# The masked row maximum: initial value from the left half instead of a separate merge, and a new order of the pieces

**Profiler page.** How to read it: one execution, slowest core, us unless ns; L and a number is a source line. 1 busy time by engine, 2 the same in 40 slices (tenths; PEclk the granted TensorE clock), 3 DMA queues, 4 the chain that set the end, 5 groups by cost and what they waited for, 6 DMA issues and landing times. The chain is left out here.

```text
span 695.4 us, 17363 instructions
## 1 busy us (share of the span) xinstructions
PE 563.9 (81%) x5898; PEld 457.4 (66%) x5899; DVE 468.3 (67%) x1376; ACT 330.9 (48%) x725; POOL 382.3 (55%) x387
## 2 busy tenths in 40 slices
PE   1797989898998989999999989898999726029890
PEld 1445777777786877778786868777778715029780
DVE  7685868686868787777868687877876475104562
ACT  1443636454646556564646465565644324015550
POOL 8005657474767676555667676755559540531344
PEclk9778999999999999999999999999999965559996
DMA  4423223141404050513324050505120040563530
GB/s 113 91 61 88 64 65 82 40 93 37 100 18 106 20 117 0 125 27 91 67 59 102 16 125 1 117 1 124 36 73 3 25 123 2 217 175 120 178 122 13
DMA packets 36275, 52.83 MB, mean 76 GB/s; under 512 B 4193, under 2 KB 24196, under 8 KB 36241
## 3 DMA queue, kind: packets, MB, share of 16 engines
q1 hardware_dynamic: 34704, 49.21, 27.6%
q0 software_dynamic: 1536, 3.19, 1.3%
HBM read 12.66 MB, written 6.90 MB: 28 GB/s over the span
## 5 line engine op out<-in xcount | busy, mean ns | idle before, releaser
L348 POOL TENSOR_TENSOR probs_lo<-probs 128x1024 f16<-128x1024 f32 (+2 forms) x250 | 279.2, 1148 | 5.3
L529 ACT ACTIVATE probs<-banks 128x512 f32<-128x512 f32 (+3 forms) x384 | 171.4, 489 | 124.7 <-PE banks L605 120.6
L591 PE MATMUL banks<-K,T 128*128 128x512 f32 (+3 forms) x384 | 148.0, 424 | 31.5 <-DMA K<-K 28.7
L343 POOL TENSOR_SCALAR_AFFINE_SELECT probs<-probs 128x512 f32<-128x512 f32 x64 | 41.0, 641 | 210.9 <-ACT probs L529 210.9
L413 DVE CUSTOM_DVE_ANT_0 junk<-banks,mask_rows 128x512 bf16<-128x512 f32 (+3 forms) x256 | 119.9, 487 | 44.8 <-PE banks L591 42.3
L603 PE MATMUL banks<-T,K 128*128 128x512 f32 (+3 forms) x384 | 138.7, 369 | 0.8 <-ACT probs L529 0.5
L605 PE MATMUL banks<-T,K 128*128 128x512 f32 (+3 forms) x384 | 128.7, 346 | 0.0
L591 PEld LDWEIGHTS banks<-K,T 128*128 128x128 f32 x384 | 70.7, 197 | 78.8 <-DMA K<-K 22.3
L620 PE MATMUL banks<-v_hi,probs 128*128 128x65 bf16 x1152 | 113.1, 195 | 5.6 <-DVE probs_lo L486 3.4
L620 PEld LDWEIGHTS banks<-v_hi,probs 128*128 128x128 bf16 x1152 | 104.9, 98 | 14.9 <-issue 11.9
L622 PE MATMUL banks<-v_lo,probs 128*128 128x64 f16 x1152 | 112.5, 194 | 0.0
(11 more groups left out here) (133 smaller groups left out, 731.0 us busy)
## 6 DMA issues: line engine op xcount, KB each, us to landing
T<-q_lo SPq DMA_DIRECT2D x32, 256.0 KB, 3.8
T<-T SPq DMA_DIRECT2D x32, 256.0 KB, 4.9
K<-K SPq DMA_DIRECT2D x32, 256.0 KB, 4.4
w_now<-weights SPq DMA_DIRECT2D x24, 322.0 KB, 2.6
xs_rows<-blank SPq DMA_DIRECT2D x8, 390.0 KB, 2.8
W<-in_L_attn_W_qkv_dram SPq DMA_DIRECT2D x16, 192.0 KB, 4.3
weights<-in_L_ffn_W_dram SPq DMA_DIRECT2D x8, 256.0 KB, 2.7
aux<-xs_rows SPq DMA_DIRECT2D x1, 1584.0 KB, 8.1
```

Source lines behind the costliest of these rows:

```text
L348: pool.tensor_tensor(probs_lo[:, s, part], probs[:, s, part], probs_hi[:, s, part], ALU.subtract).then_inc(s_plo, 1)
L529: act.activation(probs[:, s, OFF[j] + c:OFF[j] + c + w], ps_s[:, n % RING_S, 0:w], ACT.Exp, scale=SCALE).then_inc(s_exp, 1)
L591: pe.matmul(ps_m[:, n % RING_M, 0:w], T1[:, b, s, P * i:P * i + P], K1[:, b, s, c:c + w], start=True, stop=True).then_inc(full["M"], 1)
```

**Old kernel.**

- median of 3 runs: 697.16 us (693.39 to 697.69)
- span of the profiled execution: 695.4 us
- TensorE busy (matmul): 563.9 us, 81%
- VectorE busy: 468.3 us, 67%
- GpSimd busy: 382.3 us, 55%
- ScalarE busy: 330.9 us, 48%
- mean granted TensorE clock: 0.917

**Reference program.**

```python
x = L0_attn_inputs                      # (2, 1024, 128); 16 heads of 64
x = x + layernorm(attn(layernorm(x), W_qkv, W_out))
x = x + layernorm(ffn(layernorm(x), router_W, router_b, W1, b1, W2, b2))

# attn, for each batch and head, l = 1024:
score = einsum('bihd,bjhd->bijh', q, k) / D ** 0.5
mask = tril(ones((l, l)))
masked_score = score * mask + 1e30 * (mask - 1.0)
wmat = softmax(masked_score, axis=2)    # needs the maximum of every row
out = einsum('bijh,bjhd->bihd', wmat, v).reshape(b, l, H * D) @ W_out
```

**Modification.** Four rows are wider than 512 keys, and so have a left and a right piece. Before, each piece wrote its maximum into its own column of `mx_half` and an operation at the end of the step took the larger of the two. Now the left piece writes into `mx_left`, and the masked operation on the right piece starts from that value and writes the row's maximum into `mx`. The pieces are put in a new order, the left ones of two rows ahead of their right ones, and the clearing of `mx_half` goes.

```diff
-MAX_PIECES = [(i, c, min(512, P * (i + 1) - c)) for i in range(8) for c in range(0, P * (i + 1), 512)][::-1]
+MAX_PIECES = [(7, 0, 512), (6, 0, 512), (7, 512, 512), (6, 512, 384), (5, 0, 512), (4, 0, 512), (5, 512, 256),
+              (4, 512, 128), (3, 0, 512), (2, 0, 384), (1, 0, 256), (0, 0, 128)]
...
-            mx_half = sbm("mx_half", [P, 2, 2, IT])
+            mx_left = sbm("mx_left", [P, 2, IT])
...
-                pool.memset(mx_half[:], -3.0e38).then_inc(s_const, 1)
...
                 def row_max(g, s, n):
                     i, c, w = MAX_PIECES[n]
                     dve.wait_ge(full["M"], NM * g + n + 1)
-                    dst = mx_half[:, s, c // 512, i:i + 1]
                     if c + w == P * (i + 1):
 
+                        so_far = -3.0e38
+                        if c > 0:
+                            dve.wait_ge(s_max, NM * g + MAX_PIECES.index((i, 0, 512)) + 1)
+                            so_far = mx_left[:, s, i:i + 1]
                         dve.sem_inc(s_carry_max, 1)
                         dve.tensor_tensor_reduce(junk[:, n % RING_M, 0:w], ps_m[:, n % RING_M, 0:w], mask_rows[:, 512 - w:], 1.0,
-                                                 -3.0e38, ALU.add, ALU.max, dst).then_inc(s_max, 1)
+                                                 so_far, ALU.add, ALU.max, mx[:, s, i:i + 1]).then_inc(s_max, 1)
                     else:
-                        dve.tensor_reduce(dst, ps_m[:, n % RING_M, 0:w], AX_X, ALU.max).then_inc(s_max, 1)
-                    if n == NM - 1:
-                        dve.wait_ge(s_max, NM * g + NM)
-                        dve.tensor_tensor(mx[:, s, :], mx_half[:, s, 0, :], mx_half[:, s, 1, :], ALU.max
-                                          ).then_inc(s_max_all, 1)
+                        dve.tensor_reduce(mx_left[:, s, i:i + 1], ps_m[:, n % RING_M, 0:w], AX_X, ALU.max).then_inc(s_max, 1)
...
                 def max_turned(g, s, bank):
-                    pe.wait_ge(s_max_all, g + 1)
+                    pe.wait_ge(s_max, NM * g + NM)
                     pe.transpose(ps_r[0:IT, bank, 0:P], mx[:, s, :], identf[:]).then_inc(full["R"], 1)
```

More of the change, by code:

```diff
@@ L168, in build @@
         s_carry_max = sem("s_carry_max")
-        s_max_all = sem("s_max_all")
         s_mh = sem("s_mh")
@@ L271, in _ @@
                 max_rows(0, 0, 0)
-                sp.wait_ge(s_const, 9)
+                sp.wait_ge(s_const, 8)
                 sp.dma_start(weights[:, :, F + FT:], b2_d.partition_broadcast(P)).then_inc(s_weights, 16)
@@ L385, in _ @@
                                           ALU.subtract, ALU.mult).then_inc(s_xn, 1)
-                dve.wait_ge(s_const, 9)
+                dve.wait_ge(s_const, 8)
                 def q_low(u, b, i, bank):
@@ L663, in _ @@
                 turn_tokens(1)
-                pe.wait_ge(s_const, 9)
+                pe.wait_ge(s_const, 8)
                 for i in range(NM):
```

**Forecast.** TensorE was taken to bound the attention stage. Later second query remainders added 2.1 us and shorter transpose waits took off 0.9, so +1.2 us gave 698.4 us, between 692.5 and 704.5, with chance 0.82 of staying within 1%.

**After the run.** About level: a run takes 0.47% more time than it did.

| | before | changed |
|---|---|---|
| median of 18 runs | 697.01 us (693.35 to 699.2) | 699.92 us (696.7 to 702.27) |
| ratio | | 1.0047, 95% interval 1.0029 to 1.0064 |
| span of the profiled execution | 695.4 us | 698.5 us |

What follows compares the result with a forecast made beforehand.

Steps and rivals of the forecast that it cites:

- The saving falls into idle time: VectorE, attention steps: the merge goes, about 474 ns a step, nearly all into 1.56 us of idle before the next first maximum.
- At most 0.9 us comes back at the transpose: TensorE's two waits for the merged maximum, 2.7 us in all: a merge each can go, 0.9 us at most.
- 0.13 us later in each of sixteen even steps: VectorE between the query remainders: new pieces take 1.24 for 1.11 us, delaying K; sixteen steps make 2.1 us.
- The longer pieces ahead of the first remainder fall into VectorE's wait for ScalarE: VectorE before the first query remainder: the longer pieces fall into the 0.57 us in which it waits for ScalarE.
- An initial value read from memory costs an instruction of its own, 0.47 us, and the time is about 706 us: Strongest slower way: second remainder 0.6 us late in 16 steps, 9.6 us less 0.9; slower by over 1% had chance 0.11.

**Why the prediction was right.**

It said 698.4 us, slower by 1.2 us and within 1%; measured were 699.92 us for 697.01, a ratio of 1.0047 (1.0029 to 1.0064). The side, the path and the size of the delay on it were right. The sum was not right term by term, and that it came this close is in part luck, as the steps below show.

**The main cause is the new order of the pieces ahead of the second query remainder** (the subtraction on VectorE whose end releases the DMA copies of the queries). With the initial value kept, the merge gone, and pieces of the old widths put ahead of the remainders, the kernel took 696.68 us against 696.62 (ratio 1.0007, 0.9983 to 1.0030): the loss is gone. With the new order VectorE ends that remainder 0.13 us later in an even step (6.60 for 6.47 us after the split of the maxima). The four query copies start with its end and the copies of K follow them in the queue, so K lands 0.13 us later (16.51 for 16.38), and the first product of the odd step, which waits for it, starts 0.13 us later (1.03 for 0.90 us). The odd step takes 16.33 us for 16.21. That the landing sets the odd step shows where the copies of K were issued ahead of a load of weights: they landed 0.45 us earlier, and the odd step became 0.50 us shorter. An addition of about 0.9 us on VectorE put ahead of the remainder made a pair of steps 0.87 us longer and the kernel 1.5% slower, though by the wait for the projection's bank inside the even step and not by K; the same addition at the end of the even step gave 1.0000.

**Of the 3 us this path shows 1.25.** In the two profiled executions the 22 steps from the ninth split on take 1.25 us longer. The first eight steps show nothing of it: there the odd steps take 17.5 to 18.9 us in either kernel, each with a fall of the granted clock to half. The rest, 1.9 us, lies behind the last step (see below, what is not settled).

The Trainium skill, page "DMA: Bandwidth & Descriptors", section "Anatomy of one DMA — SWDGE (gpsimd) path", notes that a wait for a semaphore happens on the issuing sequencer before the transfer is handed over, not in the DMA engines. The trace agrees: the queue issued the first query copy at 277.86 us, 0.03 us after the remainder's end at 277.83, and the copies of K, whose input ScalarE had written by 280.24 us, stood behind the query copies and the load of weights until 282.39.

**"The saving falls into idle time": right.** The merge is gone and VectorE is busy 10.9 us less, but from the ninth split on, where the steps are regular, no step became shorter by it (even steps 15.52 us for 15.51, odd ones 16.33 for 16.21). VectorE waited 1.57 us ahead of the odd step's first maximum, as before (1.56).

**"At most 0.9 us comes back at the transpose": the wait shrank, but the time did not come back.** The two waits of the transpose for the finished maximum fell from 2.7 to 1.5 us, and the first step became 1.25 us shorter (15.05 for 16.30); by the end of that step 1.3 us were gained. But the step behind it then waited 1.8 us longer for K (4.3 for 2.5) and became 1.3 us longer (18.77 for 17.48); its end came at 74.34 us for 74.37.

**"0.13 us later in each of sixteen even steps": right in size, wrong in its parts and in its count.** The forecast took it from the durations of the two pieces between the remainders, 1.24 for 1.11 us. But pieces on VectorE overlap, and from start to start they took 1.07 us before; the new ones without the read would take 0.01 us more, as the changed kernel with a constant for the initial value shows, and with it they take 0.07 more. So the widths gave 0.01 us there and the read of the initial value 0.06 us. Fifteen even steps, not sixteen, project queries, and eleven of them, those from the ninth split on, show the delay in the time: 1.25 us in all for the 2.1 of the forecast.

**"The longer pieces ahead of the first remainder fall into VectorE's wait for ScalarE": this step failed.** They do fall into that wait on VectorE, but the third piece is also 512 instead of 384 columns wide on TensorE. The first projection starts behind it, at 0.35 for 0.29 us, ScalarE gets it later, and the first remainder ends 0.06 us later whatever VectorE does. With the third piece 384 wide again and the rest of the old widths ahead of the remainders, the projection started at 0.30 us and the first remainder ended at 3.99 (4.04 with the change, 3.98 before). That 0.06, the 0.01 and the read's 0.06 make the 0.13 us. The read costs nothing in the time where the pieces around it are shorter: with the old widths a read stood between the remainders too, but the two pieces took 1.02 us from start to start.

**"An initial value read from memory costs an instruction of its own, 0.47 us, and the time is about 706 us": no.** No instruction was added; the masked maximum became longer by 54 ns at 512 columns (745 for 691 ns) and 66 ns at 384 (615 for 549).

**What is not settled.** The forecast had no term for the 1.9 us behind the last step (160.0 us for 158.1). They come with the granted clock: the fall to half near the end of attention lasts 6.8 us in the changed kernel (552.0 to 558.8) for 3.4 before (552.5 to 555.9), and a later low stretch ends at 630.5 us for 627.6. This is one profiled execution of each kernel, but with the copies of K issued ahead of the load of weights the two kernels differ there in the same way (160.2 us for 157.8, a fall of 6.8 us for 3.4). In none of the other profiled executions is this part longer than 159.4 us or that fall longer than 3.4; with the new order and the merge kept they were 158.7 and 3.4, with the old widths and the initial value kept 157.8 and 3.4. So this part seems to belong to the full change, but that is argued from two profiled executions, and what brings it about was not tried.

**What to carry to other kernels.**

Between jobs that feed a DMA chain, a piece of other work costs what it delays that chain, not what it adds to its engine: here 0.13 us on an engine that is 65% busy was paid in every pair of steps from the ninth split on, while 10.9 us saved on it gave back nothing that the ends of the steps show. So when work is reordered, compare the end of the job that releases the copies, from start to start in the timeline rather than by summed durations, and on every engine in front of it: the width of a piece moved TensorE's next projection as well as VectorE. And look at what stands in one queue ahead of the copy that is waited for: with the copies of K issued ahead of a load that nothing waited for, the same kernel took 686.78 us instead of 697.07, in part by falls of the clock that did not come. And when a wait shrinks, look at the next one: the 1.3 us gained by the end of the first step were lost at the next wait for K.

**What the runs showed of the hardware that was not expected.**

- TensorE's granted clock fell to half, from 2.4 to 1.2 GHz, for 3.4 us at a time behind waits for K, in some steps and not in others. With the new order and the merge kept, odd steps with a fall took 17.75 us for 16.41, and five of them in a profiled execution cost 6.7 us; the odd steps between them had waits as long (1.60 to 1.63 us) and no fall, and the changed kernel, with slightly longer waits (1.65 to 1.82 us), showed none there. The length of the wait alone does not decide it, and an experiment whose time moves by 1% can owe it to this.
- The same small addition of two operands in SBUF took 0.95 us (median of 15) between the pieces and 0.41 us (median of 16) behind the merge; the merge itself took between 0.17 and 1.69 us. The Trainium skill, page "GPSIMD Engine Reference", section "Specifications", says that GpSimd and VectorE share their interfaces to SBUF, with contention when a VectorE instruction has two inputs there. The traces agree, and they give the price: what was left of the one GpSimd subtraction that was running when the operation started. Each of the 16 merges that started inside a subtraction ended 0.02 us behind that subtraction's end, whether 0.69, 0.77 or 1.67 us of it were left (0.71, 0.80 and 1.69 us); of the other 16, which started while none was running, all but one took 0.17 us and that one 0.23. The addition between the pieces typically started with 0.66 us of a subtraction left and ended 0.28 us behind it; behind the merge it started in a subtraction's last 0.05 us and took 0.41, as it did beside none (0.42).
- Two copies of K that were issued 0.65 us earlier (12.00 for 12.65) landed only 0.45 us earlier: behind the query copies without the load of W between them they took longer to issue, 2.26 for 1.68 us, and from issue to landing, 5.0 for 4.4 us (median).
